# Two-layer transformer kernel: the expert stage computed feature-major for 512 tokens at a time

**Trace summary.** The page is one execution under the profiler, slowest core; times in us unless marked ns, Lnnn a source line. Parts: engine busy times, 40 slices in busy tenths (PEclk is TensorE's granted clock), DMA queues, the critical chain, the costliest instruction groups (busy, mean ns, idle before and its releaser), DMA issues.

```text
span 370.6 us, 9981 instructions
## 1 busy us (share of the span) xinstructions
PE 310.6 (84%) x3283; PEld 279.6 (75%) x3283; DVE 294.7 (80%) x795; ACT 230.0 (62%) x526; POOL 125.7 (34%) x245
## 2 busy tenths in 40 slices
PE   6777578777787779999999999999997686679854
PEld 4767456555565679999999999999996676579754
DVE  3888769999997797788787878888564778599994
ACT  3567476666663666776858676766446346467881
POOL 3545728878882410002020201010323566522000
PEclk9899969999998999999999999999999899869999
DMA  7415100000000000000000000000000000000001
GB/s 250 137 30 202 50 2 4 4 0 1 0 1 2 2 1 2 0 3 1 2 1 0 0 0 0 3 1 2 2 1 0 3 0 2 1 0 17 28 23 50
DMA packets 3570, 7.64 MB, mean 21 GB/s; under 512 B 400, under 2 KB 2448, under 8 KB 3408
## 3 DMA queue, kind: packets, MB, share of 16 engines
q1 hardware_dynamic: 3536, 7.22, 5.9%
HBM read 6.17 MB, written 1.05 MB: 19 GB/s over the span
## 4 chain that ended last, share of the span: by engine, by line
PE 51%; DVE 25%; issue 16%; ACT 3%; POOL 2%; DMA 1%; DVEq 1%; POOLq 0%; SPq 0%; ACTq 0%
PE ps L472 20%; PE ps L486 6%; PE ps L497 4%; DVE arena_f L1080 4%; PE ps L499 3%; PE ps L498 3%; DVE arena_f L1332 3%; DVE arena_f L1351 2%; DVE arena_f L1322 2%; DVE rowmax L1070 2%; PE ps L609 2%; PE ps L290 1%; DVE xn L1013 1%; DMA x<-in_x 1%; DVE moments L1003 1%
## 5 line engine op out<-in xcount | busy, mean ns | idle before, releaser
L835 ACT ACTIVATE arena_f<-ps 128x176 f32<-128x176 f32 x160 | 50.8, 319 | 44.8 <-PE ps L472 42.4
L1175 DVE SCALAR_TENSOR_TENSOR arena_f<-arena_f,wexp,ps 128x176 f32<-128x176 f32 x160 | 59.0, 392 | 7.8 <-ACT arena_f L835 4.5
L472 PE MATMUL ps<-gu_hi,xT_hi 128*128 128x352 f32 x160 | 57.4, 359 | 4.1 <-DVE arena_f L1175 4.1
L1402 POOL COPY mean<-meanvar 128x2 f32<-128x2 f32 (+1 forms) x32 | 7.0, 217 | 153.1 <-DVE meanvar L1007 142.0
L472 PE MATMUL ps<-gu_hi,xT_lo 128*128 128x352 f32 x160 | 52.2, 326 | 0.0
L472 PE MATMUL ps<-gu_lo,xT_hi 128*128 128x352 f32 x160 | 51.9, 325 | 0.0
L1183 DVE TENSOR_TENSOR arena_r<-ps,arena_r 128x512 fp32r<-128x512 f32 x64 | 39.6, 622 | 7.4 <-ACT arena_r L841 5.3
L841 ACT CAST arena_r<-ps 128x512 fp32r<-128x512 f32 x64 | 33.9, 535 | 7.0 <-PE ps L486 3.3
L486 PE MATMUL ps<-const,arena_f 128*128 128x128 f32 x224 | 34.7, 274 | 0.0
L472 PEld LDWEIGHTS ps<-gu_hi,xT_hi 128*128 128x128 f32 x160 | 30.4, 190 | 5.0 <-DVE arena_f L1175 4.7
L497 PE MATMUL ps<-arena_r,down_hi 128*128 128x256 f32 x112 | 33.6, 300 | 0.5 <-DVE arena_r L1183 0.4
(11 more groups left out here) (151 smaller groups left out, 874.1 us busy)
## 6 DMA issues: line engine op xcount, KB each, us to landing
arena_f<-in_gu SPq DMA_DIRECT2D x1, 1760.0 KB, 7.5
arena_f<-in_ctx SPq DMA_DIRECT2D x8, 128.0 KB, 2.4
out<-x SPq DMA_DIRECT2D x8, 128.0 KB, 1.9
arena_f<-in_down SPq DMA_DIRECT2D x1, 896.0 KB, 5.0
x<-in_x SPq DMA_DIRECT2D x1, 768.0 KB, 6.7
arena_f<-in_w SPq DMA_DIRECT2D x1, 384.0 KB, 3.1
arena_f<-in_w SPq DMA_DIRECT2D x1, 261.0 KB, 7.0
const<-in_const SPq DMA_DIRECT2D x1, 259.0 KB, 4.3
```

Of the source, the lines that this page charges most:

```text
L472: mm = pe.matmul(ps[:, bank_of(i, u), 0:UW], a[:, s, i * P:(i + 1) * P], b[:, u * UW:(u + 1) * UW], start=(k == 0), stop=(k == 2))
L835: act.activation(silu[:, b], ps[:, b, 0:INTER], ACT.Silu).then_inc(S["silu_done"], 1)
L1175: dve.scalar_tensor_tensor(out=hid[:, i, u * INTER:(u + 1) * INTER], in0=silu[:, bank_of(i, u)], scalar=wexp[:, s, i, u:u + 1], in1=ps[:, ...
```

**Old kernel.**

| what | value |
|---|---|
| time, median of 3 runs (lowest, highest) | 373.26 us (372.73, 376.94) |
| profiled execution, its own time | 372.38 us |
| its span | 370.6 us |
| busy over the span: PE, PEld, DVE, ACT, POOL | 310.6, 279.6, 294.7, 230.0, 125.7 us |
| mean granted TensorE clock | 0.961 of full |
| PE busy, 120 to 125, 125 to 130, 130 to 135, 135 to 140 us | 3.36, 3.57, 3.32, 4.98 of 5 us |
| PE busy, 255 to 265, 265 to 275, 275 to 285, 285 to 295 us | 9.81, 9.83, 8.54, 6.34 of 10 us |
| expert matmuls L472, 480 in all | 352 columns each |
| turns of hidden values L486, 224; down matmuls L497 to L499, 336 | 128 and 256 columns |
| table loads of ScalarE, two per pair | 1.28 us each |

**Reference program.**

```python
logits = x_flat @ gate_w.T
scores = softmax(logits); in_topk = one_hot(top_k(scores, 2)).sum(axis=1)
w = scores * in_topk                                      # [token, 8]
gu = einsum('nh,eih->nei', x_flat, experts_gate_up)       # 8 experts, 2 * 176 features
g, u = gu[..., :176], gu[..., 176:]
expert_out = einsum('nei,ehi->neh', silu(g) * u, experts_down)
out = einsum('neh,ne->nh', expert_out, w)
shared = silu(x_flat @ shared_gate_w.T) * (x_flat @ shared_up_w.T) @ shared_down_w.T   # 352 features
out = out + sigmoid(x_flat @ shared_expert_gate_w.T) * shared
```

**Patch.** The weights become the stationary operand, and the 512 tokens of a quarter (four tiles) stream. For each of 14 chunks of 128 features: three matmuls give the gate values, three the up values, and one more spreads the routing weights over the features (a 0/1 selection matrix times the turned weights, high and low part in one product). VectorE forms silu * up and then that times the spread weight, two instructions over 512 tokens; ScalarE rounds the high part and GpSimd subtracts to get the low part; three down matmuls follow three chunks later. The hidden values are not turned any more. Routing is done for four tiles at a time; the gate weights are now the streaming operand of the logits. The expert weights arrive in four parts through two buffers instead of in two whole transfers, and the selection matrix is loaded beside them. The loops of ScalarE in the first attention and of all engines in the expert stage are written out. The diff, with the routing's small steps and the removed functions left out:

```diff
+QT = 4
+NQ = NT // QT
+QW = QT * P
+NCH = NQ * HC
+RAW_GU, RAW_DOWN = 2 * HPAD // NQ, HPAD // NQ
+RAW = RAW_GU + RAW_DOWN
+SEL_ROWS = 32
...
+            for j in range(2):
+                sp.dma_start(raw[:, j], moe_d[:, j * RAW:(j + 1) * RAW]).then_inc(S[f"raw_in{j}"], 16)
             sp.dma_start(wff[:], wff_d).then_inc(S["wff_in"], 16)
+            for j in range(2, NQ):
+                sp.wait_ge(S["w_low"], 2 * QT * (j - 1))
+                sp.dma_start(raw[:, j % 2], moe_d[:, j * RAW:(j + 1) * RAW]).then_inc(S[f"raw_in{j % 2}"], 16)
...
+            def x_turn(q, bank=7):
+                pe.wait_ge(S["gxn_ready"], 2 * q + 2)
+                if q >= 3:
+                    pe.wait_ge(S["x2_ready"], QT * (q - 2))
+                for i in range(QT):
+                    mm = pe.transpose(ps[:, bank, i * P:(i + 1) * P], xn[:, i // 2, i % 2, :], ident)
                 mm.then_inc(S["gxT_done"], 1)
+            def logits(q, bank=7):
+                pe.wait_ge(S["gxT_hi"], q + 1)
+                pe.wait_ge(S["gxT_lo"], q + 1)
+                for i in range(QT):
+                    o = ps[:, bank, i * 16:i * 16 + NGATE]
+                    hi, lo = (a[:, q % 2, i * P:(i + 1) * P] for a in (xq_hi, xq_lo))
+                    pe.matmul(o, hi, w_hi[:, W_GATE:W_GATE + NGATE], start=True, stop=False)
+                    pe.matmul(o, hi, w_lo[:, W_GATE:W_GATE + NGATE], start=False, stop=False)
+                    mm = pe.matmul(o, lo, w_hi[:, W_GATE:W_GATE + NGATE], start=False, stop=True)
                 mm.then_inc(S["gl_done"], 1)
+            def weights_turn(q, bank=7):
+                pe.wait_ge(S["wsplit_ready"], q + 1)
+                for i in range(QT):
+                    mm = pe.transpose(ps[0:SEL_ROWS, bank, i * P:(i + 1) * P], wsplit[:, i], ident)
+                mm.then_inc(S["wT_done"], 1)
+            def gate(n):
+                q, c = divmod(n, HC)
+                if c == 0:
+                    pe.wait_ge(S["gxT_hi"], q + 1)
+                    pe.wait_ge(S["gxT_lo"], q + 1)
+                if n >= 2:
+                    pe.wait_ge(S["silu_done"], n - 1)
+                o, cols = ps[:, n % 2, :], slice(c * P, (c + 1) * P)
+                pe.matmul(o, gu_hi[:, cols], xq_hi[:, q % 2], start=True, stop=False)
+                pe.matmul(o, gu_lo[:, cols], xq_hi[:, q % 2], start=False, stop=False)
+                pe.matmul(o, gu_hi[:, cols], xq_lo[:, q % 2], start=False, stop=True).then_inc(S["gate_done"], 1)
+            def up(n):
+                q, c = divmod(n, HC)
+                if n >= 2:
+                    pe.wait_ge(S["prod_done"], n - 1)
+                o, cols = ps[:, 2 + n % 2, :], slice(HPAD + c * P, HPAD + (c + 1) * P)
+                pe.matmul(o, gu_hi[:, cols], xq_hi[:, q % 2], start=True, stop=False)
+                pe.matmul(o, gu_lo[:, cols], xq_hi[:, q % 2], start=False, stop=False)
+                pe.matmul(o, gu_hi[:, cols], xq_lo[:, q % 2], start=False, stop=True).then_inc(S["upm_done"], 1)
+            def spread(n):
+                q, c = divmod(n, HC)
+                if c == 0:
+                    pe.wait_ge(S["wT_ready"], q + 1)
+                if n >= 2:
+                    pe.wait_ge(S["hid_ready"], n - 1)
+                pe.matmul(ps[:, 4 + n % 2, :], sel[:, c * P:(c + 1) * P], wT[:, q % 2], start=True,
+                          stop=True).then_inc(S["wb_done"], 1)
+            def down(n):
+                q, c = divmod(n, HC)
+                pe.wait_ge(S["h_hi_ready"], n + 1)
+                pe.wait_ge(S["h_lo_ready"], n + 1)
+                if c == 0 and q >= 1:
+                    pe.wait_ge(S["yT_kept"], q)
+                o, cols = ps[:, 6, :], slice(c * P, (c + 1) * P)
+                pe.matmul(o, down_hi[:, cols], h_hi[:, n % 4], start=(c == 0), stop=False)
+                pe.matmul(o, down_lo[:, cols], h_hi[:, n % 4], start=False, stop=False)
+                pe.matmul(o, down_hi[:, cols], h_lo[:, n % 4], start=False, stop=(c == HC - 1)).then_inc(S["chunk_down"], 1)
+            def y_back(q, bank=7):
+                pe.wait_ge(S["yT_kept"], q + 1)
+                if q + 2 < NQ:
+                    pe.wait_ge(S["wT_ready"], q + 3)
+                for i in range(QT):
+                    mm = pe.transpose(ps[:, bank, i * P:(i + 1) * P], yT[:, i * P:(i + 1) * P], ident)
                 mm.then_inc(S["y_done"], 1)
+            def moe(n):
+                q, c = divmod(n, HC)
+                gate(n)
+                if n == 0:
+                    weights_turn(0, 1)
+                    pe.wait_ge(S["oT_ready"], NT)
+                up(n)
+                if n == 0:
+                    out_proj(NT - 1, 1)
+                spread(n)
+                if c == X_TURN and q + 1 < NQ:
+                    if q == 0:
                         pe.wait_ge(S["x1_ready"], NT)
+                    x_turn(q + 1)
+                if c == X_TURN + 3 and q + 1 < NQ:
+                    logits(q + 1)
+                if c == X_TURN + 10 and q + 1 < NQ:
+                    weights_turn(q + 1)
+                if n >= 3:
+                    down(n - 3)
+                if c == HC - 1 and 1 <= q < NQ - 1:
+                    y_back(q - 1)
+                if c == 5 and q == NQ - 1:
+                    y_back(q - 1)
...
             pe.wait_ge(S["w_hi_ready"], 2)
             pe.wait_ge(S["w_lo_ready"], 2)
             pe.wait_ge(S["diff_ready"], 2 * NT)
-            route_turn(0, 0, 3)
+            x_turn(0, 3)
             turn(NT - 1, 1)
             values(NT - 2, 0)
-            route_logits(0, 0, 3)
+            logits(0, 1)
             values(NT - 1, 1)
-            route_back(0, 3)
             out_proj(NT - 3, 1)
             out_proj(NT - 2, 0)
             pe.wait_ge(S["w_low"], 2 * NT)
-            steps(pe, 0, 2, NPAIR - 2, NPAIR, moe)
+            pe.wait_ge(S["sel_ready"], 1)
+            for n in range(NCH):
+                moe(n)
...
+            pe.wait_ge(S["silu_done"], NCH)
             q1_turn(0, 0)
-            keep_warm(12, 6)
-            down(NPAIR - 1, part_of_down(0), 1)
-            pe.wait_ge(S["x2_ready"], NT - 2)
+            down(NCH - 3)
+            pe.wait_ge(S["x2_ready"], QT * (NQ - 1))
             q1_proj(0, 0)
-            down(NPAIR - 1, part_of_down(1), 1)
+            down(NCH - 2)
+            q1_turn(1, 1)
+            down(NCH - 1)
+            pe.wait_ge(S["prod_done"], NCH)
             scores1(0, 0)
-            q1_turn(1, 1)
-            down(NPAIR - 1, part_of_down(2), 1)
             q1_proj(1, 1)
...
+            def route_exp(q):
+                act.wait_ge(S["gl_diff"], q + 1)
+                act.wait_ge(S["gl_neg"], q + 1)
+                act.activation(ge[:, :, 0:NGATE], gd[:, :, 0:NGATE], ACT.Exp).then_inc(S["gexp_done"], 1)
+                act.activation(gl[:, :, 7], gd[:, :, 0], ACT.Silu)
+            def weights_keep(q, bank=7):
+                act.wait_ge(S["wT_done"], q + 1)
+                act.wait_ge(S["wT_zero"], 1)
+                if q >= 2:
+                    act.wait_ge(S["wb_done"], HC * (q - 1))
+                act.copy(wT[0:SEL_ROWS, q % 2], ps[0:SEL_ROWS, bank, :]).then_inc(S["wT_ready"], 1)
+            def silus(n):
+                act.wait_ge(S["gate_done"], n + 1)
+                if n >= 2:
+                    act.wait_ge(S["prod_done"], n - 1)
+                act.activation(silu[:, n % 2], ps[:, n % 2, :], ACT.Silu).then_inc(S["silu_done"], 1)
+            def hid_high(n):
+                act.wait_ge(S["hid_ready"], n + 1)
+                if n >= 4:
+                    act.wait_ge(S["chunk_down"], n - 3)
+                act.copy(h_hi[:, n % 4], h[:, n % 3]).then_inc(S["h_hi_ready"], 1)
+            def keep_y(q):
+                act.wait_ge(S["chunk_down"], HC * (q + 1))
+                if q >= 1:
+                    act.wait_ge(S["y_done"], q)
+                act.copy(yT, ps[:, 6, :]).then_inc(S["yT_kept"], 1)
+            def moe(n):
+                q, c = divmod(n, HC)
+                silus(n)
+                if n >= 1:
+                    hid_high(n - 1)
+                if c == X_TURN + 1 and q + 1 < NQ:
+                    x_high(q + 1)
+                if c == 3 and q >= 1:
+                    keep_y(q - 1)
+                if c == X_TURN + 5 and q + 1 < NQ:
+                    route_exp(q + 1)
+                if c == X_TURN + 11 and q + 1 < NQ:
+                    weights_keep(q + 1)
+            x_high(0, 3)
             attend(NT, 0, NT // 2)
+            act.wait_ge(S["k_staged"], NT)
             act.wait_ge(S["vblk_staged"], 2 * NT)
             route_exp(0)
+            weights_keep(0, 1)
+            for n in range(NCH):
+                moe(n)
+            hid_high(NCH - 1)
...
+            def route_split(q):
+                dve.wait_ge(S["wtok_ready"], 2 * q + 2)
+                dve.wait_ge(S["wsplit_zero"], 1)
+                if q >= 1:
+                    dve.wait_ge(S["wT_done"], q)
```

(151 more changed lines are left out.)

350 lines of the change are left out of this document (112 added, 238 removed).

**After the run.** The kernel now needs 3.4% more time.

The changed kernel takes 387.34 us (median of 4 runs, 386.05 to 388.77) against 374.77 us for the kernel before on the same chip: ratio 1.0335, 95% interval 1.025 to 1.0421, so it is slower. Its profiled execution took 386.05 us, with a span of 384.3 us (before: 372.38 and 370.6).

The account below looks back on a forecast made before the run. TensorE was taken as the limit of the expert stage: 155 us before, 139 after, 16 less; 6 back for lumps and some 4 gained at the end make about 14 net. Forecast 359 us, range 350 to 371.

Parts of the forecast that it names:

- gain of 16 us of TensorE time: Expert stage: TensorE needs 139 us after the change, against 155 us for eight pairs of tiles before.
- Matmul cost: Expert stage: a 512-column matmul takes 0.225 to 0.23 us, ten make a chunk of 2.28 us, 56 chunks 128 us.
- what surrounds them: Expert stage, beside the chunks: turns of x, weights and y, and logits, estimated at 3 us a quarter, 11 in all.
- Other engines keep up: Expert stage: VectorE (28 us against 35 a quarter), ScalarE and GpSimd all fit on average into 2.28 us a chunk.
- the strongest way to a slower kernel: Expert stage: shared memory slows VectorE or GpSimd; at 2.9 us a chunk, 162 plus 11 us, time 391; slower has 0.08.
- Stalls: Expert stage: lumps of 2.5 to 3 us (table loads, four centrings) cost 1.5 us a quarter, 6 in all.
- the slack of two banks: Expert stage: the allowance that lumps of 2.5 to 3 us exceed, giving 1.5 us back a quarter.
- The sum: Whole kernel: TensorE's 16 us less, 6 back for lumps, some 4 gained at the end; net gain about 14 us.
- The ends: End of the expert stage: the last chunk's path and first routing replace turns and fillers costing some 4 us more.

**Why the forecast was wrong.**

The forecast was 359 us, from a gain of 16 us of TensorE time in the expert stage, less 6 for stalls, plus 4 at the end of the stage. Measured were 387.34 us against 374.77.

**The main cause.** The time is lost by the order of work in the queues of the engines and not by the feature-major form: TensorE meets turns of small operands before VectorE and GpSimd have delivered them. With the same instructions, some of them moved to other places in their queues, the kernel took 360.82 us, 0.967 of the kernel before. The largest part is inside the expert stage: with the turn of the routing weights one chunk later and the centring of x earlier, and nothing else, it went from 387.34 to 371.51 us, while its waits in the steady stage fell from 13.8 to 3.7 us. That the whole is faster than the kernel before is shown by 360.82 us against 373.13 beside it. That this lies near the forecast of 359 is in part luck: its stage is 19 us shorter than before, where the forecast net of stalls had 10, and its second attention 7 us longer, where the forecast had a gain.

**Matmul cost: right.** Expected were 0.225 to 0.23 us for a matmul over 512 columns, 128 us for the 56 chunks, and 11 us for what surrounds them. Measured were 0.2325 us, 560 times that is 130.2 us. The stage after took 169.2 us; less 130.2, less 19.3 us of waits in it, less 8.5 us of clock (mean 0.95 over 169 us, 0.05 x 169) leaves 11.2 us for the turns and logits. Taken off in the same way, the kernel before comes to about 161 us of work (169.6 less 7 of waits and 1.7 of clock) against 141 after, so the forecast gain of 16 us was there, and somewhat larger.

**Other engines keep up: right on average.** VectorE's product took 686 ns (0.69 expected), ScalarE's two passes 597 and 614 (590), GpSimd's low part 1,292 (1,200). That VectorE or GpSimd runs slower while both use the same memory was the strongest way to a slower kernel by the forecast, with 2.9 us a chunk. That did not occur: the large products kept their time, and when the waits were ordered away the chunks ran at 2.33 us and the stage in 150.6 us. A small form of it did: a routing step of VectorE took 1.33 us instead of 0.19 where it ended with GpSimd's low part, and TensorE's wait behind it was 1.1 us longer each time (2.52 to 2.55 against 1.41 and 1.46).

**Stalls, the step that failed.** The forecast named the right lumps, of 2.5 to 3 us (table loads, centrings), but set against them the slack of two banks, and so allowed "1.5 us back a quarter, 6 in all". Measured were 19.3 us of waits from the first expert matmul to the last down product (summed over the timeline of TensorE). The banks did absorb the lag of VectorE: none of the ten waits that make up the 19.3 us stood at a gate or up matmul. What has no such slack are the small turns, for which TensorE stops at once. The turn of the weights stands directly behind the matmuls of chunk 11 of a quarter, and the routing's last step stands in VectorE's queue behind the products of chunk 10. VectorE was late with these, by 2.64 us in the first quarter and 1.54 in the second, because of ScalarE's table loads and its own routing, and the three turns waited 2.55, 1.46 and 2.55 us. With the turn one chunk later VectorE was just as late, 2.64 us, and the wait was 0.22 us. TensorE meets the turn of x in chunk 1, when GpSimd has started its four centring steps, 3 us in all, only behind the low part of the last chunk of the quarter before (2.52 and 2.22 us, and 4.37 for the first one). An average of busy time per chunk can't show such a wait, because it asks how much an engine does and not when its queue comes to it.

**The clock, left out.** The sum priced everything at full clock. After three of the five long waits in the steady part the granted clock was 0.50, 1.2 GHz, and a matmul took 0.43 us; over the stage about 8.5 us went this way (0.05 x 169, an estimate). Filling the pauses with matmuls whose results are not used brought 3.4 us back (3.2 in the stage) although no turn came earlier by itself and 60 matmuls came on top, and the clock was 1.00 in the steady stage; with the waits ordered away it was 1.00 too. So in this stage the low clock needs a pause, and the dense stream does not bring it; not every pause brought it.

**The ends, with the wrong sign.** The forecast took 4 us of gain where turns and fillers had closed the stage before. Instead the first expert matmul came 4.3 us later and the second attention took 9.9 us longer (32.8 against 22.9). At the start VectorE routes four tiles before it adds tile 13 to x, on which a projection ahead of the experts waits, 4.90 us; with that order mended and the second quarter centred early the first expert matmul came at 116.1 us instead of 120.1, and the kernel took 383.45 us, 3.9 less. In the second attention GpSimd waits for the moments of pair 6 ahead of centring pair 3, and stands 6.37 us; moved behind pair 3, the stretch took 28.9 us, 3.9 less, of which up to 1.8 can be a higher clock. Before, seven of eight pairs of tiles had been added to x some 16 us or more before the expert stage ended at 285.4 us, and one pair came late (287.3); now it is four tiles, at 294.7 us, 5.4 us after the stage's end. The kernel with all three orders mended still took 29.9 us there, 7 more than before. What of that is the late quarter, what the missing filler work and what the clock was not tried.

**The sum, in hindsight.** Span 370.6 to 384.3: start +4.3, stage -0.4, second attention +9.9, the rest -0.2 (the parts are rounded). In the stage the removed work, about 19 us by the run with all orders mended (169.6 to 150.6), was used up by 12 us more of waits (7 to 19.3) and 7 us more of clock (1.7 to 8.5).

**What to carry to other kernels.**

When a stage is rebuilt, count for each hand-over between engines where the producer's instruction stands in its own queue and which event lets it start, and put the consumer later than that by at least the lag that a lump on the producer's side can build up, here 2.64 us or one chunk; free average time on both engines does not protect from such a wait in every round, and double buffers take up a lag only for the work that goes through them. Price a pause on TensorE at more than its length: here 10.1 us of waits ordered away made the stage 15.1 us shorter. When the unit of work doubles (pairs to quarters), look at the first stage behind it as well: waits on the last unit that were harmless in a queue may now stand ahead of work that is ready.

**What the runs showed of the hardware.**

The clock does not follow each pause. After waits of 2.55, 2.22 and 2.55 us it was 1.2 GHz; after 2.52 and 1.46 us it stayed at 2.4. With only GpSimd's order in the second attention changed, the same wait of 2.2 us on the turn of x was not followed by the low clock, and with the way into the stage changed all five waits were. So executions with such pauses can differ with nothing changed at that place: the mean clock from 150 to 255 us was 0.95 in the changed kernel and 0.92 in the last one named.

At the low clock a matmul of this type (fp32r, 512 columns) starts every 0.43 us, 512 columns at 1.2 GHz (0.427). At the full clock it is 0.2325 us and not 512 at 2.4 GHz (0.213); for 352 columns the rows before gave 0.16 and for 256 columns 0.12. The Trainium skill, "TensorE: Matmul & The Clock Gate", under "Wait — 56ns, not 53.3ns?", gives columns over 2.4 GHz and some 2.5 ns, 215.7 ns for 512, from other matmuls than these. The trace is 17 ns over that, and the measurement decides for this type.

The same page, in the table at its head, lists the queues of ScalarE, VectorE and GpSimd as strictly first in, first out. The trace agrees: GpSimd stood for 6.37 us ahead of work whose data were ready, and did the centring of pair 3 as soon as an edit put it ahead in the queue.
